# A graph-network and mixture-of-experts stack on one core: edge features split on TensorE and ScalarE, and the node update made in four parts

**Profile.** How to read it: one execution, slowest core, us unless ns; L and a number is a source line. 1 busy time by engine, 2 the same in 40 slices (tenths; PEclk the granted TensorE clock), 3 DMA queues, 4 the chain that set the end, 5 groups by cost and what they waited for, 6 DMA issues and landing times.

```text
span 567.9 us, 7110 instructions
## 1 busy us (share of the span) xinstructions
PE 511.2 (90%) x2545; PEld 421.5 (74%) x2545; DVE 452.7 (80%) x695; ACT 375.9 (66%) x392; POOL 185.1 (33%) x155
## 2 busy tenths in 40 slices
PE   4865598698999999999999999999898579999995
PEld 3643486586888888888888888888787367888884
DVE  7987834479798889889988988988975787776675
ACT  1533435569899899999989999998974614333430
POOL 2327527725425643743664464200000010000001
PEclk9889599899999999999999999999998869999999
DMA  8911026624324333422432342206005924655301
GB/s 233 283 44 37 2 78 197 181 69 143 81 72 146 91 93 111 129 79 90 145 102 82 112 148 59 91 1 237 4 0 190 311 82 142 220 170 172 136 6 39
DMA packets 38510, 65.41 MB, mean 115 GB/s; under 512 B 11156, under 2 KB 19608, under 8 KB 38488
## 3 DMA queue, kind: packets, MB, share of 16 engines
q1 hardware_dynamic: 28888, 33.66, 18.9%
q0 software_dynamic: 9600, 31.46, 18.5%
HBM read 63.54 MB, written 1.57 MB: 115 GB/s over the span
## 4 chain that ended last, share of the span: by engine, by line
PE 77%; DVE 13%; issue 3%; POOL 2%; ACT 2%; DMA 2%; DVEq 0%; SPq 0%
PE pc L904 26%; PE pg L916 9%; PE pg L1087 8%; PE pb L885 5%; PE pb L1063 4%; PE pa L885 4%; PE pa L1063 4%; PE pb L871 2%; POOL edge_rows L445 2%; PE pa L871 2%; DVE oh_s L1166 2%; DVE oh_d L1166 2%; PE pc L755 2%; PE pg L1036 1%; PE pc L989 1%
## 5 line engine op out<-in xcount | busy, mean ns | idle before, releaser
L445 POOL DMA_INDIRECT edge_rows<-xs_rows,idx_rows x60 | 83.6, 1393 | 122.6 <-PE pa L885 94.9
L904 PE MATMUL pc<-w_hi,h_hi 128*128 128x512 f32 x232 | 91.8, 396 | 2.4 <-DVE pre L1348 2.4
L904 PE MATMUL pc<-w_hi,h_lo 128*128 128x512 f32 x232 | 90.4, 389 | 0.0
L904 PE MATMUL pc<-w_lo,h_hi 128*128 128x512 f32 x232 | 90.2, 389 | 0.0
L575 ACT ACTIVATE t<-t 128x1024 f32<-128x1024 f32 x62 | 65.6, 1058 | 13.5 <-DVE t L1308 12.6
L445 POOL DMA_INDIRECT edge_rows<-xd_rows,idx_rows x60 | 66.0, 1101 | 19.4 <-issue 18.0
L464 POOL TENSOR_TENSOR rstd<-var_eps,minus_half 128x1 f32<-128x1 f32 x6 | 4.8, 808 | 199.6 <-DVE var_eps L1493 199.6
L577 ACT ACTIVATE t<-t 128x1024 f32<-128x1024 f32 x62 | 65.8, 1061 | 2.0
L904 PEld LDWEIGHTS pc<-w_hi,h_hi 128*128 128x128 f32 x232 | 43.6, 188 | 11.2 <-issue 2.8
L1348 DVE TENSOR_TENSOR pre<-pc,b_rows 128x512 f32<-128x512 f32 x58 | 37.2, 682 | 16.7 <-PE pc L904 16.7
L904 PEld LDWEIGHTS pc<-w_hi,h_lo 128*128 128x128 f32 x232 | 43.5, 188 | 9.2
(11 more groups left out here) (308 smaller groups left out, 1214.3 us busy)
## 6 DMA issues: line engine op xcount, KB each, us to landing
fw_raw<-in_L_ffn_W_dram SPq DMA_DIRECT2D x16, 1024.0 KB, 7.3
w_sb<-in_L_gnn_W_dram SPq DMA_DIRECT2D x2, 2048.0 KB, 10.1
ea_raw<-in_edge_attr_dram SPq DMA_DIRECT2D x4, 512.0 KB, 7.7
fb_rows<-in_L_ffn_b_dram SPq DMA_DIRECT2D x8, 256.0 KB, 5.9
w_sb<-in_L_gnn_weight_dram SPq DMA_DIRECT2D x1, 1024.0 KB, 8.6
w_raw<-in_L_gnn_W_dram SPq DMA_DIRECT2D x1, 1024.0 KB, 8.0
w_sb<-in_L_gnn_W_dram SPq DMA_DIRECT2D x1, 1024.0 KB, 11.1
edge_rows<-xs_rows,idx_rows POOLq DMA_INDIRECT x60, 4.0
```

The lines of the kernel that those rows point to most:

```text
L445: pool.indirect_dma_start(edge_rows[:, s % 2, which, t, :], None, (xs_rows, xd_rows)[which][:, :], bass.IndirectOffsetOnAxis(idx_rows[:, w ...
L904: last = pe.matmul(dest[:, j, :], a[:, parity, k, at], b[:, k, :], start=n == 0, stop=n == 3 * DC - 1)
```

**Timings so far.**

- runs: 570.19, 571.71, 573.12 us
- profiled execution: 569.94 us, span in the profile 567.9 us
- TensorE busy: 511.2 us, 90% of the span
- VectorE busy: 452.7 us, 80%
- ScalarE busy: 375.9 us, 66%
- GpSimd busy: 185.1 us, 33%
- chain that ended last, by engine: TensorE 77%, VectorE 13%, GpSimd 2%, ScalarE 2%, DMA 2%

**Reference program.**

```python
def layer1_gnn(x, src, dst, edge_attr, W1, b1, W2, b2, W3, b3, W4, b4, gamma, beta):
    edge_feat = concatenate([x[src], x[dst], edge_attr], axis=-1)    # 8192 x 1088
    h = mish(edge_feat @ W1 + b1)
    messages = mish(h @ W2 + b2)
    agg = segment_sum(messages, dst, 256)
    u = mish(concatenate([x, agg], axis=-1) @ W3 + b3)
    return layernorm(x + u @ W4 + b4) * gamma + beta
x = x + conv(layernorm(x), adjacency)            # adjacency counts the 8192 edges
x = x + shift_network(layernorm(x))
x = x + layer1_gnn(layernorm(x), ...)            # z below is this layernorm(x)
x = x + expert_network(layernorm(x), ...)
```

**Modification.** Edge features come in four loads of four transfers each into four staging buffers of their own, with no wait between them. TensorE turns the raw features twice, into two PSUM banks; ScalarE rounds one of them into the high half of eaT; TensorE subtracts that from the other by a product with a negative unit matrix, and ScalarE copies the rest into the low half. The low part of W2 is made by VectorE behind xd's first low part; those of W1 stay with GpSimd but are made behind the inverse root of the degrees and behind z. Node normalisation for the convolution is moved ahead of three quarters of the one-hots. In the update stage each slice of u has a PSUM bank of its own, mish runs slice by slice with its square on VectorE, W4's products go slice by slice for both groups of nodes, and the products of z with W3 are moved among the last message sums and behind the aggregate's transposes.

```diff
@@ -236,13 +239,21 @@
             return ((pa, pb), (pg, pa))[s][half] if isinstance(s, int) and s < 2 else l1_ps[half]
+        ea_groups = E // (AT * P)
+        def ea_bank(g, part):
+            return (pg if g in (3, 5) else pb)[:, part, :]
+        def ea_rows(c):
+            return (ea_raw[:, 0], ea_raw[:, 1], ea_third, ea_fourth)[c]
         def l2_banks(s, half):
             return pg if isinstance(s, int) and (s, half) == (0, 1) else pc
...
@@ -302,13 +315,12 @@
             for k, idx in enumerate((src, dst)):
                 sp.dma_start(idx_i[:, k, :], idx.rearrange("(t p) -> t p", p=P)).then_inc(ld_idx, 16)
             sp.dma_start(xin[:, :, :], by_node(x)).then_inc(ld_x, 16)
-            ea_tiles = edge_attr.rearrange("(t p) a -> p t a", p=P)
+            ea_tiles = edge_attr.rearrange("(g h j p) a -> p g h j a", p=P, h=2, j=AT // 2)
             def load_ea(c):
-                if c >= 2:
-                    sp.wait_ge(ea_lo_ready, 2 * c - 2)
-                sp.dma_start(ea_raw[:, c % 2], ea_tiles[:, 2 * AT * c:2 * AT * (c + 1), :]).then_inc(ld_ea[c % 2], 16)
+                for g in range(2):
+                    for h in range(2):
+                        sp.dma_start(ea_rows(c)[:, g, :, h, :], ea_tiles[:, 2 * c + g, h]).then_inc(ld_ea[c], 16)
             load_ea(0)
...
@@ -410,31 +425,18 @@
             inverse_root(var_eps[:, 0, :], var_ready, 1, rstd[:, 0, :], rstd_ready)
-            def ea_low(e):
-                pool.wait_ge(ea_hi_ready, e + 1)
-                pool.tensor_tensor(ea_hl[:, e % 2, :, 1, :], ea_raw[:, e // 2 % 2, e % 2 * AT:(e % 2 + 1) * AT, :],
-                                   ea_hl[:, e % 2, :, 0, :].bitcast(F32), ALU.subtract).then_inc(ea_lo_ready, 1)
             def w1_low(g):
                 pool.wait_ge(w1_hi_ready, g + 1)
                 pool.tensor_tensor(w1_lo[:, g], w1_sb[:, g], w1_hi[:, g].bitcast(F32), ALU.subtract).then_inc(w1_lo_ready, 1)
-            ea_low(0)
-            ea_low(1)
+            inverse_root(deg[:, :], deg_ready, 1, dinv[:, :], dinv_ready)
+            w1_low(0)
             pool.wait_ge(w_hi_ready, 1)
             pool.tensor_tensor(w1c_lo[:, :], w1c_raw[:, :], w1c_hi[:, :].bitcast(F32), ALU.subtract).then_inc(w_lo_ready, 1)
-            w1_low(0)
-            inverse_root(deg[:, :], deg_ready, 1, dinv[:, :], dinv_ready)
-            ea_low(2)
-            ea_low(3)
+            inverse_root(var_eps[:, 1, :], var_ready, 2, rstd[:, 1, :], rstd_ready)
+            inverse_root(var_eps[:, 2, :], var_ready, 3, rstd[:, 2, :], rstd_ready)
+            pool.wait_ge(z_ready, NC)
             w1_low(1)
-            inverse_root(var_eps[:, 1, :], var_ready, 2, rstd[:, 1, :], rstd_ready)
-            for e in range(4, NT // AT - 1):
-                ea_low(e)
-            inverse_root(var_eps[:, 2, :], var_ready, 3, rstd[:, 2, :], rstd_ready)
-            ea_low(NT // AT - 1)
-            pool.wait_ge(w_hi_ready, 2)
-            pool.tensor_tensor(w2_lo[:, :, :], w2_raw[:, :, :], w2_hi[:, :, :].bitcast(F32), ALU.subtract).then_inc(w_lo_ready, 1)
...
@@ -447,11 +449,12 @@
             pool.wait_ge(idx_rows_ready, 1)
-            pool.wait_ge(eaT_ready, 2)
+            pool.wait_ge(ea_lo_ps, ea_groups)
             pool.wait_ge(counted, NT // CT)
-            pool.wait_ge(w_lo_ready, 2)
+            pool.wait_ge(w_lo_ready, 1)
             pool.wait_ge(xs_stored, 16 * NC)
             gather(1, 0)
+            pool.wait_ge(w_lo_ready, 2)
             pool.wait_ge(xd_stored, 16 * NC)
             gather(1, 1)
...
@@ -470,38 +473,38 @@
             act.preload_act_table_set("natural_log_exp_and_others")
-            def ea_high(e):
-                c = e // 2
-                act.wait_ge(ld_ea[c % 2], 16 * (c // 2 + 1))
-                if e >= 2:
-                    act.wait_ge(eaT_ps, 2 * e - 2)
-                act.activation(ea_hl[:, e % 2, :, 0, :], ea_raw[:, c % 2, e % 2 * AT:(e % 2 + 1) * AT, :], ACT.Copy).then_inc(ea_hi_ready, 1)
-            def ea_out(e):
-                for n in range(2 * e, 2 * e + 2):
-                    act.wait_ge(eaT_ps, n + 1)
-                    act.activation(eaT[:, bass.ts(n, 4 * P)], pb[:, n % 2, :], ACT.Copy).then_inc(eaT_ready, 1)
+            act.wait_ge(minus_made, 2)
+            act.activation(minus_eye[:, :, :], minus_raw[:, :, :], ACT.Copy).then_inc(minus_ready, 1)
+            def ea_high(g):
+                act.wait_ge(eaT_ps, g + 1)
+                for half in range(2):
+                    act.activation(eaT[0:EA, bass.ts(2 * g + half, 4 * P)], ea_bank(g, 0)[half * EA:half * EA + EA, :],
+                                   ACT.Copy).then_inc(ea_hi_ready, 1)
+            def ea_low(g):
+                act.wait_ge(ea_lo_ps, g + 1)
+                for half in range(2):
+                    act.activation(eaT[EA:P, bass.ts(2 * g + half, 4 * P)], ea_bank(g, 1)[half * EA:half * EA + EA, :],
+                                   ACT.Copy).then_inc(eaT_ready, 1)
+            act.wait_ge(xn_coefs, 1)
+            for c in range(NC):
+                act.activation(xn[:, c, :], xin[:, c, :], ACT.Identity, bias=xn_shift[:, c:c + 1],
+                               scale=rstd[:, 0, c:c + 1]).then_inc(xn_ready, 1)
             ea_high(0)
-            ea_high(1)
-            ea_out(0)
-            ea_out(1)
+            act.wait_ge(xnT_ps, 1)
+            act.activation(xnT[:, :, :], pg.rearrange("p b (k n) -> p (b k) n", n=N), ACT.Copy).then_inc(xnT_ready, 1)
+            ea_low(0)
             act.wait_ge(ld_w1c, 32)
             act.activation(w1c_hi[:, :], w1c_raw[:, :], ACT.Copy).then_inc(w_hi_ready, 1)
-            act.wait_ge(xn_coefs, 1)
-            for c in range(NC):
-                act.activation(xn[:, c, :], xin[:, c, :], ACT.Identity, bias=xn_shift[:, c:c + 1],
-                               scale=rstd[:, 0, c:c + 1]).then_inc(xn_ready, 1)
-            act.wait_ge(xnT_ps, 1)
-            act.activation(xnT[:, :, :], pg.rearrange("p b (k n) -> p (b k) n", n=N), ACT.Copy).then_inc(xnT_ready, 1)
+            ea_high(1)
+            ea_low(1)
             act.wait_ge(ld_w1, 16)
             for g in range(2):
                 act.activation(w1_hi[:, g], w1_sb[:, g], ACT.Copy).then_inc(w1_hi_ready, 1)
-            ea_high(2)
-            ea_high(3)
             act.wait_ge(ld_w2, 16)
...
@@ -512,32 +515,34 @@
             for c in range(NC):
                 act.wait_ge(y0_ps, c + 1)
                 act.activation(y0_hi[:, c, :], pc[:, c, :], ACT.Copy, scale=dinv[:, c:c + 1]).then_inc(y0_hi_ready, 1)
-            ea_out(2)
+            ea_high(2)
+            ea_high(3)
+            ea_low(2)
             ea_high(4)
-            ea_out(3)
-            ea_high(5)
+            ea_low(3)
             act.wait_ge(x2_coefs, 1)
             for c in range(NC):
                 for cols in (slice(0, 128), slice(160, D)):
                     act.activation(x2[:, c, cols], x1[:, c, cols], ACT.Identity, bias=x2_shift[:, c:c + 1],
                                    scale=x2_scale[:, c:c + 1]).then_inc(x2_rest, 1)
-            ea_out(4)
+            ea_high(5)
+            ea_low(4)
             ea_high(6)
-            ea_out(5)
-            ea_high(7)
-            ea_out(6)
+            ea_low(5)
+            ea_low(6)
             for c in range(NC):
                 act.wait_ge(zT_ps, c + 1)
                 act.activation(zT_hi[:, :, c * P:(c + 1) * P], pc[:, c, :].rearrange("p (k n) -> p k n", n=P), ACT.Copy).then_inc(zT_hi_ready, 1)
+            ea_high(7)
             act.wait_ge(zT_lo_ready, NC)
             for c in range(NC):
                 act.activation(zT[:, :, c * P:(c + 1) * P], pc[:, c, :].rearrange("p (k n) -> p k n", n=P), ACT.Copy).then_inc(zT_ready, 1)
-            ea_out(7)
-            act.wait_ge(ea_lo_ready, NT // AT)
+            ea_low(7)
+            act.wait_ge(ea_lo_ps, 4)
             for c in range(NC):
                 act.wait_ge(xs_ready, c + 1)
...
@@ -696,18 +701,32 @@
                 act.activation(fw2_hi[:, parity], fw2_raw[:, parity], ACT.Copy).then_inc(fw2_hi_ready, 1)
-            for h in range(2):
-                act.wait_ge(u_pre, h + 1)
-                act.activation(uT[:, 2 * h:2 * h + 2, :], pre_u[:, 2 * h:2 * h + 2, :], ACT.Exp).then_inc(u_exp, 1)
-                act.wait_ge(u_cap, h + 1)
-                act.activation(uT[:, 2 * h:2 * h + 2, :], uT[:, 2 * h:2 * h + 2, :], ACT.Square, bias=1.0).then_inc(u_square, 1)
-                act.wait_ge(u_square, h + 1)
-                act.activation(uT[:, 2 * h:2 * h + 2, :], uT[:, 2 * h:2 * h + 2, :], ACT.Ln, bias=1.0).then_inc(u_ln, 1)
-                act.wait_ge(u_ln, h + 1)
-                act.activation(uT[:, 2 * h:2 * h + 2, :], uT[:, 2 * h:2 * h + 2, :], ACT.Exp, scale=-1.0).then_inc(u_r, 1)
-            for h in range(2):
-                act.wait_ge(u_ready, h + 1)
-                act.activation(uT_hi[:, 2 * h:2 * h + 2, :], uT[:, 2 * h:2 * h + 2, :], ACT.Copy, scale=-2.0).then_inc(u_hi, 1)
```

(201 more changed lines are left out.)

15 lines of the change are left out of this document (7 added, 8 removed).

**Outcome.** Change in run time: -2.8%.

The kernel after the change takes 554.49 us (median of seven runs, 553.46 to 558.49), the kernel before it beside them 571.17 us (seven runs, 569.92 to 573.13). The ratio is 0.972, with a 95% interval of 0.9695 to 0.9736: 16.2 us less.

What follows compares the result with a forecast made beforehand. Up to about 68 us VectorE, held up by GpSimd, sets the pace; in the update stage TensorE waits for u's split. Start -13 us and update -6 us make -19 us: 553 us, 8 in 10 between 545 and 562.

Steps and rivals of the forecast that it cites:

- the start of the kernel, up to the gathers: Stretch up to about 68 us: VectorE freed from stalls beside GpSimd subtractions, less extra TensorE and ScalarE work; -13 us.
- counts: One-hot stage: VectorE comparisons stalled by GpSimd subtractions for 7.4 us; without them counts come about 7 us earlier.
- the two y operations: VectorE, after the one-hots: 2.51 us, undisturbed about 0.4 us; a gain of 2.1 us.
- the two z operations: VectorE, beside GpSimd's subtraction for W2's low part: 6.11 us, undisturbed about 0.85 us; a gain of 5.3 us.
- The extra work of the split: Added TensorE products and ScalarE copies for edge features, in order before z's transposes: may cost 1.5 us.
- The update stage: Quarters of u and the filled gap, less the layer norm laid bare: -6 us in sum.
- Filling the gap around the aggregate's transposes: Update stage, around the aggregate's transposes: a gain of 1.7 us.
- By quarters of u: Update stage: TensorE waits until half of u is split; by quarters, W4's last product should end some 6 us earlier.
- The layer norm laid bare: End of the update stage: both node chunks now end together, which exposes 1.7 us of the layer norm.
- The strongest way to a slower kernel: Late edge features (9 us), copies before z (5 us more), quarters waiting for each other, only 9 us gained: 577 us; slower 0.04.

Runs made afterwards that it cites:

- the start alone: The kernel after the change with its update stage put back as in the kernel before: 557.9 us, ratio 0.9736 to the kernel before.

**Why the forecast held, and the term that it had too large.**

The forecast was 553 us, 19 us less; measured are 554.49 us, 16.2 us less (ratio 0.972, 0.9695 to 0.9736).

**The main cause is shown: VectorE no longer waits for GpSimd.** The forecast read VectorE operations of 1.28 and 4.63 us, beside GpSimd subtractions of 1.27 and 4.59 us, as operations of 0.28 us that were held up, and put the start of the kernel, up to the gathers, at 13 us. With everything of the change but the update stage, the kernel takes 0.9736 of the time before (15 us less), and its first gather starts 12.6 us earlier. Without the new treatment of edge features, with only the weights' low parts moved away from the one-hots and from z, it takes 0.982 (10 us less). Most of the rest is the same wait, as the traces have it: in that kernel the edge-feature subtractions left on GpSimd hold up small VectorE operations of the shift network, and from the start of y to that of z it takes 10.28 us, against 7.13 us with the new treatment of edge features. With four GpSimd subtractions that nothing uses added to the kernel after, four comparisons take 1.3 us again and the counts come 4.34 us later. The single terms fit as well: counts 6.7 us earlier (forecast about 7), the two y operations 0.64 us instead of 2.51 (forecast 0.4), the two z operations 1.00 us instead of 6.11 (forecast 0.85).

Which VectorE work is held up shows in the same traces. `tensor_scalar` on SBUF data is: comparisons, y, z, ohT. So is an operation on two SBUF tensors: with only the weights' low parts moved, the last sum of the shift network took 1.33 us beside a GpSimd subtraction of 1.27 us, and 0.23 us without one. Beside a GpSimd subtraction of 4.54 us, VectorE subtractions that read one tensor from PSUM took 0.7 us each, as they do alone.

The Trainium skill, page "SBUF — State Buffer", section "Who interferes with whom", says that VectorE in its two-port modes (those that also use a pair of SBUF ports which it shares with GpSimd) and GpSimd exclude each other for a whole instruction, and that the one that issues later waits in full. It also says that a VectorE instruction with at most one SBUF input outside these modes does not contend. The traces fit both: comparisons of 1.28 to 1.31 us beside subtractions of 1.27 to 1.29 us, and 0.7 us for the ones that read PSUM. In which mode an operation ran is not seen in them.

**The extra work of the split had the right size at another place, which is luck.** The forecast took 1.5 us off for TensorE and ScalarE work in their queues before z's transposes. There it cost nothing that can be seen: counts (6.7 us), y (1.9 us) and z (5.1 us) add up to 13.7 us, and the first product with W1 came 13.7 us earlier. The first gather came only 12.2 us earlier. Of the 1.5 us between, 1.1 us are the low part of the last feature group, which TensorE now makes between the two node chunks of that product.

**The update stage, from the last message sums to the layer norm behind W4, is the term that missed.** Forecast: 6 us. Alone, on the kernel before, it gave 4 us (ratio 0.993, 0.9902 to 0.9958). On top of the start it gave about 1 us by the ratios (0.972 against 0.9736 for the start alone), with intervals that overlap. The start alone gave 15 us, but 1.5 us of that are TensorE's clock in the update stage, whose work was as before; with its first gather 12.6 us earlier, the forecast of 13 us for the start was near, and what the sum of 19 us had too much is the update's. In the traces of the whole change against the kernel before, the way from layer 2 of the last edges to the first normalised chunk of the last layer is 2.8 us shorter (402.25 to 456.68 before, 392.62 to 444.30 after). Of its three parts:

- Filling the gap around the aggregate's transposes was forecast at 1.7 us, and it is 1.7 us: from that layer 2 to the copy of the message sums 24.07 us instead of 25.76.
- By quarters of u, W4's last product was forecast to end 6 us earlier. Counted from the first product with W3's second half, it ended 4.6 us earlier (15.9 against 20.5 us). Of these, 1.5 us are TensorE's clock in the profile of the kernel before: the first 27 products there had 0.64, in the kernel after 1.00. With halves of u and those products at 1.00 (the start alone) the stretch took 19.0 us, so the quarters gave about 3 us, half of the forecast. The first slice can't begin when it is ready: its products ended at 421.90 us, but VectorE was splitting W4 until 423.25 us, and its first operation on the slice started at 423.17 us.
- The layer norm laid bare was put at 1.7 us and is 3.4 us: from the end of W4's last product to the first normalised chunk, 8.14 us instead of 4.77. Behind u, VectorE's queue holds two sums (1.3 us) and the split of the first expert weights (2.29 us). Before the change these, and the first chunk's norm, ran while TensorE still did W4's products. Now TensorE is done at 436.16 us and VectorE comes to the norm at 437.04 us, with both chunks still to do. With W4's products taken chunk by chunk and that split put behind the norms, the way from W3 to the first chunk fell from 24.06 to 21.8 us; in the whole kernel, at 554.17 us, a gain of this size can't be told from the spread.

So the 3 us that the quarters won on TensorE were lost again in the norm (3.4 us). With halves of u as before and only the gap filled, the kernel takes 554.4 us (0.9703, 0.9669 to 0.9736), the time of the whole change: slices of u in PSUM banks of their own brought nothing that can be measured. In the profiles the way from the copy of the message sums to the first chunk is 27.6 us with slices, in each of three, and 27.17 to 28.67 us with halves, longer where TensorE's granted clock was lower; whether the slices gain or lose some tenths of a microsecond in the kernel's time stays open.

The strongest way to a slower kernel, late edge features and copies piling up before z, did not come about: the convolution's first product started at 40.81 us instead of 47.33.

**What to carry to other kernels.**

An operation that takes several times its usual time, and ends with an operation of another engine, may be a wait, even where no semaphore shows one; put the other engine's work there and take it away to see. Move the off-path GpSimd work to where VectorE reads PSUM or idles before thinking of a new algorithm: that alone gave 10 of the 16 us. When a chain is cut into slices on one engine, look at what stands behind it in the next engine's queue: work hidden behind a long run of products is on the path as soon as the run is short.

**What the runs showed of the hardware.**

GpSimd can be the one that is held up too: its power of 128x2 values took 1.08 us beside VectorE sums of two SBUF tensors, in both kernels, and 0.69 to 0.73 us elsewhere. And TensorE's clock can weigh as much as a small change. In the kernel after, the same product of 512 columns takes 0.63 us at a granted clock of 0.50 (the lower level, 1.2 GHz) and 0.39 us at 1.00 (2.4 GHz). The first 27 products of 256 columns with W3's second half took 4.7 us at a mean of 0.64 in the kernel before, and 3.2 us at 1.00 in the kernel with the start of the change alone, with the same instructions in this stage. In both, TensorE had waited 1.61 us just before for the same subtraction, so what made the difference stays open.
